# A two-layer block with a routed mixture of experts: the tables that invert the routing get a place and a time of their own, and w2 is loaded at the start

## The diff under test

The tables of all four inversions get places in memory of their own outside w2. The third and fourth table (q = 2 and 3) are multiplied by VectorE, no longer by ScalarE; the first two are multiplied by ScalarE one fold earlier. The third inversion stands ahead of fold 20 (before: 21), the fourth ahead of fold 23 (before: after the last fold). ScalarE scales its half of the tokens in one piece behind fold 3 (before: two pieces, behind folds 5 and 6). w2 is loaded behind w1, at the start. Of the splits of `wt_next` those of experts 0 and 1 are made by VectorE ahead of the slot list, the rest of that work stands behind it, and GpSimd makes none. The four loads of x are issued by two engines in turn, and one warming group of TensorE is shorter.

```diff
-                (arena[:, sq_at:sq_at + 64 * HOT], w2_words[:, 0:64 * HOT], "p (n r) -> p n r", dict(r=128)),
-                (arena[:, last_whole:last_whole + HOT * TILES], w2_words[:, 64 * HOT:(64 + TILES) * HOT],
...
+                (64 * HOT, ((arena, sq_at), (arena, spare), (arena, sq_at), (turn, 0)), "p (n r) -> p n r", dict(r=128)),
+                (TILES * HOT, ((arena, last_whole), (arena, spare + 64 * HOT), (arena, last_whole), (turn, 64 * HOT)),
...
-        INVERT_BEFORE = (2 * CHUNKS + 1, 2 * CHUNKS + 5, 3 * CHUNKS + 3, 4 * CHUNKS)
+        INVERT_BEFORE = (2 * CHUNKS + 1, 2 * CHUNKS + 5, 3 * CHUNKS + 2, 4 * CHUNKS - 1)
+        PARTS_ACT = 2
...
         @block.sync
-            for q in range(XL):
+            for q in range(0, XL, 2):
...
+            sp.dma_start(w2_sb[:, :, :, :], w2).then_inc(ld["w2"], 16)
             sp.dma_start(b2_sb[:, :, :].rearrange("p e c -> p (e c)"), b2.to_broadcast([128, E * C])).then_inc(ld["b2"], 16)
...
-            move(1)
-            sp.wait_ge(slot_ready, INVERT)
-            sp.dma_start(w2_sb[:, :, :, :], w2).then_inc(ld["w2"], 16)
-            for t in range(2, TILES):
+            for t in range(1, TILES):
                 move(t)
...
         @block.gpsimd
-            for e in range(SPLIT_POOL - 1):
-                next_low_of(e)
...
-                if t == SLOT - 1:
-                    next_low_of(SPLIT_POOL - 1)
...
         @block.scalar
+            for q in range(1, XL, 2):
+                at = slice(q * TOK // XL, (q + 1) * TOK // XL)
+                act.dma_start(x0_sb[:, at], x[:, at]).then_inc(ld[f"x{q}"], 16)
...
-                    if (i, s) in ((0, CHUNKS - 1), (1, 0)):
-                        act.wait_ge(trstd_ready, 1)
-                        for w in range(W // 2 + i * W // 4, W // 2 + (i + 1) * W // 4):
...
+                    if (i, s) == (0, J):
+                        act.wait_ge(trstd_ready, 1)
+                        for w in range(W // 2, W):
+                            last = act.activation(xt[:, 1 + w, 0:C], xt[:, 1 + w, 0:C], ACT.Identity, scale=trstd[:, w:w + 1])
+                        last.then_inc(xt_ready, 1)
+                    if n + 2 in INVERT_BEFORE[:PARTS_ACT]:
+                        number_parts(INVERT_BEFORE.index(n + 2))
                     copy_low(n)
...
-            number_parts(INVERT - 1)
-            act.wait_ge(hot_ready, INVERT)
+            act.wait_ge(hot_paired, INVERT)
...
         @block.tensor
-            keep_warm(6, 2)
+            keep_warm(6, 1)
...
             def invert(q):
-                pe.wait_ge(hot_ready, q + 1)
+                if q < PARTS_ACT:
+                    pe.wait_ge(hot_ready, q + 1)
+                else:
+                    pe.wait_ge(hot_paired, q + 1)
...
-            invert(INVERT - 1)
...
         @block.vector
             def hot_numbers(q):
...
+                if q >= PARTS_ACT:
+                    last = dve.tensor_scalar(v[:, :, 0, :], v[:, :, 0, :], cst_col(PART_NO), None, ALU.mult)
+                last.then_inc(hot_paired, 1)
...
+            for e in range(SPLIT_DVE):
+                dve.wait_ge(wt_copied, (e + 1) * J)
+                dve.tensor_copy(wt_next_high[:, e, :, :], wt[:, e, 0:NEXT, :]).then_inc(next_high, 1)
+            for e in range(SPLIT_DVE):
+                dve.wait_ge(next_high, e + 1)
+                dve.tensor_tensor(wt_next_low[:, e, 0:NEXT, :], wt[:, e, 0:NEXT, :], wt_next_high[:, e, :, :],
+                                  ALU.subtract).then_inc(next_low, 1)
 
 
             dve.wait_ge(slot_ready, INVERT)
...
+            for n in range(E * J - WHOLE_DVE, E * J):
+                dve.wait_ge(fold_ready, n + 1)
+                dve.tensor_copy(wt[:, n // J, :, n % J * 128:(n % J + 1) * 128],
...
-            for e in range(SPLIT_POOL, E):
-                dve.wait_ge(next_high_act, e + 1)
+            for e in range(SPLIT_DVE, E):
+                dve.wait_ge(next_high_act, e + 1 - SPLIT_DVE)
```

More of the change, by code:

```diff
@@ L249, in program @@
         w2_sb = sb("w2_sb", [128, E, J, C])
[L250 to L253, removed]
-                (arena[:, sq_at:sq_at + 64 * HOT], w2_words[:, 0:64 * HOT], "p (n r) -> p n r", dict(r=128)),
-                (arena[:, last_whole:last_whole + HOT * TILES], w2_words[:, 64 * HOT:(64 + TILES) * HOT],
-                 "p (n v t) -> p n v t", dict(v=2, t=TILES))))
         b2_sb = sb("b2_sb", [128, E, C])
@@ L282, in program @@
             part(turn, 2 * 2 * KS * 128 + at_hid + INNER + 160 + n * TILES, [TILES]) for n in range(6))
+        hot_rows_sb, hot_nums_sb = (
+            [region[:, at:at + words].bitcast(BF16).rearrange(how, **dims) for region, at in places]
+            for words, places, how, dims in (
+                (64 * HOT, ((arena, sq_at), (arena, spare), (arena, sq_at), (turn, 0)), "p (n r) -> p n r", dict(r=128)),
+                (TILES * HOT, ((arena, last_whole), (arena, spare + 64 * HOT), (arena, last_whole), (turn, 64 * HOT)),
+                 "p (n v t) -> p n v t", dict(v=2, t=TILES))))
         hood_r = part(hood_parts, 0, [2, 2 * KS, 128])
@@ L429, in program @@
         WHOLE_DVE = 2
-        SPLIT_POOL = 3
+        SPLIT_DVE = 2
         BANDS_EARLY = 2
@@ L566, in fold_taps @@
                                    ALU.mult).then_inc(wef_pooled, 1)
[L568 to L571, removed]
             for i in range(PAIRS):
@@ L717, in two_experts @@
                         act.activation(tsd[:, :], tvar[:, :], ACT.Sqrt).then_inc(tsd_out, 1)
-                    if (i, s) in ((0, CHUNKS - 1), (1, 0)):
-                        act.wait_ge(trstd_ready, 1)
-                        for w in range(W // 2 + i * W // 4, W // 2 + (i + 1) * W // 4):
-                            last = act.activation(xt[:, 1 + w, 0:C], xt[:, 1 + w, 0:C], ACT.Identity, scale=trstd[:, w:w + 1])
-                        if i:
-                            last.then_inc(xt_ready, 1)
                     n = nth(i, s)[0]
@@ L731, in two_experts @@
                                        ps[:, a + 1, 0:(KC - KA) * 128].rearrange("p (k i) -> p k i", i=128), ACT.Copy)
-                    if s == CHUNKS - 2 and i + 1 < PAIRS:
+                    if s == J and i + 1 < PAIRS:
                         copy_natural(i + 1)
-                    if n + 1 in INVERT_BEFORE[:-1]:
-                        number_parts(INVERT_BEFORE.index(n + 1))
+                    if (i, s) == (0, J):
[5 more added lines that the diff above has]
+                        number_parts(INVERT_BEFORE.index(n + 2))
                     copy_low(n)
@@ L739, in number_parts @@
                 act.wait_ge(hot_paired, q + 1)
-                v = hot_nums_sb[q % 2][:, :, 0, :]
+                v = hot_nums_sb[q][:, :, 0, :]
                 act.activation(v, v, ACT.Copy, scale=cst_col(PART_NO)).then_inc(hot_ready, 1)
@@ L760, in _ @@
             act.wait_ge(fold_ready, E * J)
-            for e in range(E - 1):
+            for e in range(SPLIT_DVE, E - 1):
                 next_high_of(e)
@@ L982, in two_experts @@
                         natural(i, 4).then_inc(nat_dve, 1)
-                    if s == 3 and i + 1 < PAIRS:
+                    if s == 2 and i + 1 < PAIRS:
                         pool_naturals(i + 1)
                         natural(i + 1, 0).then_inc(nat_dve, 1)
-                    if s == 5 and i + 1 < PAIRS:
+                    if s == 4 and i + 1 < PAIRS:
                         natural(i + 1, 2).then_inc(nat_dve, 1)
@@ L990, in invert @@
             def invert(q):
-                pe.wait_ge(hot_ready, q + 1)
+                if q < PARTS_ACT:
+                    pe.wait_ge(hot_ready, q + 1)
+                else:
+                    pe.wait_ge(hot_paired, q + 1)
                 for n in range(HOT):
-                    last = mm(ps[:, 0, 0:2 * TILES], hot_rows_sb[q % 2][:, n, :], hot_nums_sb[q % 2][:, n, :, :].rearrange("p v t -> p (v t)"),
+                    last = mm(ps[:, 0, 0:2 * TILES], hot_rows_sb[q][:, n, :], hot_nums_sb[q][:, n, :, :].rearrange("p v t -> p (v t)"),
                               q == 0 and n == 0, q == INVERT - 1 and n == HOT - 1)
@@ L1394, in hot_rows @@
             def hot_rows(q):
-                if q >= 2:
-                    dve.wait_ge(slot_ready, q - 1)
-                match(hot_rows_sb[q % 2], 128, row_half, q)
+                if q == 2:
+                    dve.wait_ge(slot_ready, 1)
+                if q == 3:
+                    dve.wait_ge(hoods_stored, 16 * HOOD_STORES)
+                match(hot_rows_sb[q], 128, row_half, q)
             def hot_numbers(q):
-                v = hot_nums_sb[q % 2]
+                v = hot_nums_sb[q]
                 match(v[:, :, 0, :], TILES, tile_half, q).then_inc(hot_tiled, 1)
                 dve.wait_ge(hot_tiled, q + 1)
-                dve.tensor_tensor(v[:, :, 1, :], v[:, :, 0, :],
-                                  pair_half[:, q * HOT:(q + 1) * HOT].unsqueeze(2).to_broadcast([P, HOT, TILES]), ALU.mult).then_inc(hot_paired, 1)
```

(20 more changed lines are left out.)

## The computation

```python
# x: (4, 96, 32, 32); DIM 96, E = 8 experts, INNER = 384, K = 2 chosen for each token
x = x + L0_conv(_gn(x))        # group norm, then the experts below
x = x + L1_conv(_gn(x))        # spectral mixer, not touched by the change

def _expert(x, g, b, W1, B1, DW, BDW, W2, B2):
    xn = (x - mean) / sqrt(var + EPS) * g + b              # over the channels
    h = einsum('bchw,ic->bihw', xn, W1) + B1
    h = depthwise_conv_3x3(h, DW) + BDW
    return einsum('bihw,ci->bchw', gelu(h), W2) + B2
logits = einsum('bchw,ec->behw', x, wg) + bg
vals, idx = top_k(softmax(logits), 2)
out = sum over the two chosen e of vals[e] / vals.sum() * expert_e(x)
```

## Where the time went without the edit

| what | value |
|---|---|
| median of 3 runs (range) | 572.38 us (570.5 to 572.38) |
| the profiled execution: its time, its span | 569.57 us, 567.6 us |
| busy share of TensorE, VectorE, ScalarE, GpSimd | 87%, 68%, 37%, 38% |
| 60 to 80 us (folds): TensorE, VectorE, ScalarE busy, granted clock | 14.52, 17.00, 14.87 us, 0.91 |
| 80 to 104 us (folds, last inversion): the same | 16.20, 11.84, 15.92 us, 0.87 |
| 104 to 130 us (first gathers, w2): the same | 12.91, 12.83, 7.29 us, 0.83 |
| 150 to 250 us (tile loop): the same | 99.77, 72.30, 32.16 us, 1.00 |

### Its profile

One profiled execution on the slowest core, in us unless ns is written; L12 is line 12 of the kernel. 1 busy time (PEld: TensorE's weight loads), 2 busy tenths in 40 slices (PEclk: granted clock), 3 DMA queues, 4 the chain that ended last, 5 costly groups with the idle time before them and its releaser, 6 DMA issues.

```text
span 567.6 us, 10240 instructions
## 1 busy us (share of the span) xinstructions
PE 494.3 (87%) x2815; PEld 430.9 (76%) x2816; DVE 388.0 (68%) x605; ACT 211.0 (37%) x510; POOL 216.8 (38%) x245
## 2 busy tenths in 40 slices
PE   2776776738999999999999999999999996888686
PEld 1565665428999999999999999999999993565543
DVE  4979957546777767777777777777777742954854
ACT  0566756612333333333333333332333322434244
POOL 0412442612444434444343434343444227983000
PEclk9976879877999999999999999999999999889999
DMA  6500960298877676666666666666766445300003
GB/s 176 138 2 5 196 136 1 69 213 189 203 204 203 204 200 200 199 201 200 195 201 198 198 199 199 200 202 177 225 197 200 141 103 186 146 1 0 1 0 111
DMA packets 57679, 85.43 MB, mean 151 GB/s; under 512 B 8324, under 2 KB 48900, under 8 KB 57430
## 3 DMA queue, kind: packets, MB, share of 16 engines
q1 hardware_dynamic: 48964, 49.83, 32.2%
q0 software_dynamic: 7952, 35.23, 21.6%
q10 hardware_dynamic: 738, 0.05, 0.1%
HBM read 42.84 MB, written 10.13 MB: 93 GB/s over the span
## 4 chain that ended last, share of the span: by engine, by line
PE 73%; DVE 10%; ACT 7%; DMA 6%; issue 2%; SPq 1%; POOL 1%; DVEq 0%; ACTq 0%; POOLq 0%
PE ps L894 65%; PE ps L1027 4%; PE ps L963 3%; DMA w_sb<-in_w 2%; ACT wt_parts L710 2%; DMA k_sb<-in_const 2%; DVE arena L1295 1%; ACT wt_parts L727 1%; DVE stats L1265 1%; DMA hood<-hoods,src_idx 1%; DMA mixed<-loop_sb,dst_idx 1%; ACT turn L721 1%; PE ps L1232 1%; DVE hood L1529 1%; DMA tail<-mixed 1%
## 5 line engine op out<-in xcount | busy, mean ns | idle before, releaser
L894 PE MATMUL ps<-wt_parts,hood_parts 128*128 x852 | 186.1, 354 | 11.5 <-issue 10.4
L894 PEld LDWEIGHTS ps<-wt_parts,hood_parts 128*128 128x128 f32 x852 | 144.3, 191 | 13.3 <-issue 13.2
L591 POOL DMA_INDIRECT mixed<-loop_sb,dst_idx x71 | 69.9, 985 | 176.8 <-DVE loop_sb L1482 172.8
L1476 DVE STREAM_TRANSPOSE ps<-hood 128x896 f32<-128x896 f32 x70 | 128.0, 1828 | 13.1 <-DMA hood<-hood 5.8
L774 ACT ACTIVATE loop_sb<-ps 128x384 f32<-128x384 f32 x71 | 34.9, 491 | 224.9 <-PE ps L894 224.9
L1486 DVE COPY loop_sb<-ps 128x384 f32<-128x384 f32 x71 | 39.6, 558 | 71.1 <-PE ps L1027 71.0
L894 PEld LDWEIGHTS ps<-w_sb,loop_sb 128*128 128x128 f32 x426 | 58.6, 191 | 19.6 <-issue 1.0
L894 PE MATMUL ps<-wt_high,hood_parts 128*128 x284 | 72.8, 338 | 0.0
L586 POOL DMA_INDIRECT hood<-hoods,src_idx x48 | 47.4, 988 | 33.2 <-DMA hood<-hood 21.1
L894 PE MATMUL ps<-w_sb,loop_sb 128*128 x426 | 57.2, 270 | 0.7 <-DVE loop_sb L1486 0.7
L894 PE MATMUL ps<-wt_whole,loop_sb 128*128 x142 | 57.3, 484 | 0.0
(11 more groups left out here) (252 smaller groups left out, 652.0 us busy)
## 6 DMA issues: line engine op xcount, KB each, us to landing
hood<-hood SPq DMA_DIRECT2D x188, 112.0 KB
hood<-loop_sb SPq DMA_DIRECT2D x92, 112.0 KB
hoods<-turn SPq DMA_DIRECT2D x4, 1164.0 KB, 17.5
tail<-mixed SPq DMA_DIRECT2D x8, 384.0 KB, 5.3
arena<-in_x SPq DMA_DIRECT2D x4, 384.0 KB, 6.4
w_sb<-in_w SPq DMA_DIRECT2D x1, 1152.0 KB, 11.2
hood<-in_x SPq DMA_DIRECT2D x1, 1152.0 KB, 7.1
out<-hood SPq DMA_DIRECT2D x6, 192.0 KB, 2.1
```

Source lines behind the costliest of these rows:

```text
L591: pool.indirect_dma_start(mixed[:, :], bass.IndirectOffsetOnAxis(ap=dst_idx[:, t:t + 1], axis=0), res[:, t % RING, :], None).then_inc(scat ...
L894: return pe.matmul(o, lhsT, rhs, start=first, stop=last, **more)
L1476: dve.transpose(turned.rearrange("p (k i t) -> p t k i", k=KC, t=QUART), quarters_sb[s % TURN].rearrange("p (t j k) -> p t k j", t=QUART, ...
```

## Forecast, written ahead of the run

The prediction took a serial head of 129 us, then TensorE in the tile loop, as the bound; 10.4 us (slot list) + 4.9 us (w2), about 15 us, perhaps half a microsecond for x, gave 557.5 us, range 553.5 to 563 us.

## Measured

New time over old: 0.9585, so faster.

The kernel after took 546.69 us (median of 4 runs, 545.83 to 551.52), the kernel before beside it 571.44 us (570.36 to 572.38). The ratio is 0.9585 with a 95% interval of 0.9525 to 0.9645: 24.75 us, or 4.2%, faster. That is outside the range of the prediction, on the fast side. The profiled execution took 545.83 us, its span is 544.0 us (before: 567.6 us).

What follows compares the result with a forecast made beforehand.

Steps and rivals of the forecast that it cites:

- The folds would end 6 us earlier: Folds ahead of the slot list: tables multiplied early or by VectorE, plus tokens scaled during ScalarE's waits, save 6 us.
- the first three inversions: In the folds: multiplying their tables early or by VectorE saves 1.5, 2.4 and 2.3 us.
- the fourth: Inversion now ahead of fold 23: it adds 1.2 us to the folds.
- Scaling the tokens in one piece: In the folds: ScalarE scales the tokens while it waits anyway, saving 1 us.
- the loads of x: At the start: two queues for x may add half a microsecond of gain.
- Behind the last fold, VectorE's new work: Up to the slot list, before 7.4 us behind the last fold: one table and two splits take VectorE about 4.5 us.
- w2: 4.9 us: First tiles of the loop: without the load's wait 3.9 us go before tile step 2, faster moves gain another 1 us.
- The rival that the prediction named: Tile loop: 100 us at granted clock 0.83 cost 20 us more, giving 577 us; chance of slower 0.02.

## Looking back

### Why the prediction was too small

The prediction gave 557.5 us, 15 us faster; the kernel after took 546.69 us, 24.75 us faster than the 571.44 us of the kernel before. The direction held, the place held (all of it in the stretch ahead of the steady tile loop), the size did not. Below, "fold n" is ScalarE's copy of chunk n, timed where it starts in the trace; "tile step 2" is TensorE's step with the second tile's product, and "the last tile" the start of the last group that turns `hid`.

**The main cause of the measured gain is that the four inversions of the slot list no longer stand in the chain between the folds with a multiplication by ScalarE ahead of each.** With the old inversions alone put back into the kernel after it took 559.25 us, 12.6 us more, half of the gain. With the new places kept, but ScalarE multiplying every table right ahead of its inversion, it took 556.33 us, 9.6 us more. (By the ratios to the kernel before the two prices are 14.2 and 8.7 us.)

Step by step:

- **The folds would end 6 us earlier; they ended 10.9 us earlier. This is the first step that failed, by its size.** The prediction priced the first three inversions at 1.5, 2.4 and 2.3 us and the fourth at -1.2. Between folds 11, 13, 17, 21 and 23 the traces show 2.8, 3.4, 2.5 and -1.3 us, 7.4 instead of 5.0; with the old inversions put back alone the same stretch took 6.1 us more. The prediction saw the idle times of TensorE and of ScalarE around a multiplication, but priced them too low and gave nothing for the clock. An inversion waits at most 0.73 us now, where it had waited 1.8 to 2.7, and all four run in 1.2 us, where two of the four had taken 2.07 and 2.08 at a granted clock of 0.50. The granted clock from 58 to 90 us rose from 0.86 to 1.00.
- **Scaling the tokens in one piece, and the loads of x, were given 1.5 us together; 3.5 us were gained up to fold 11, and no run shows by what.** In the kernel before with nothing changed but w2, loaded first, and the places of the tables, fold 11 came 1.8 us earlier too, with the old loads of x, the old warming of TensorE and the tokens scaled in two pieces. One step of VectorE took 1.69 to 1.72 us beside GpSimd's work in the three traces with two pieces, and 0.22 us in the five with one. Yet with the two pieces put back the folds came only 0.9 us later, and four other kernels with the one piece had fold 11 0.6 to 1.2 us later than the kernel after as well; so the 1 us that the prediction gave the one piece is not shown. The loads of x, the shorter warming and `natural`, which the change moves one chunk earlier in TensorE's order, were put back in no run of their own. What the two pieces cost was elsewhere: the kernel lost 4.2 us, as VectorE waited 3.30 us for the store of the tokens, since the new fourth table lies in their memory. That dependence was not priced.
- **Behind the last fold, VectorE's new work was expected to leave 4.4 us of gain; it was 6.2 us.** This is the second term that failed by size. The prediction gave the multiplication of a table and the two splits about 4.5 us; they take VectorE 0.52, 1.01 and 1.81 us, 3.3 in all. The splits run beside the fourth inversion and the last fold and end at about 88.2 us, and the steps to the slot list take 1.7 us instead of 3.4, as GpSimd no longer subtracts beside them.
- **w2: 4.9 us, and this term held in its size.** In the kernel before with w2 loaded first and nothing else, the stretch from the slot list to the last tile was 4.85 us shorter: 3.8 us up to tile step 2, where 3.9 were expected, and 1.05 behind it. The kernel was 4.5 us faster. The moves came sooner only from the next tile on; the operands of step 2 stood 18.8 us behind the slot list with and without the load. Put back alone in the kernel after, the late load cost 5.8 us. There TensorE did not wait for w2 itself (it landed in 6.6 us), but the next move came late.
- **GpSimd's splits were given no price; this is the step that was left out.** The stretch behind the slot list shrank by 8.2 us, not 4.9. With the splits put back, and with them VectorE's copies of the last two whole chunks ahead of the slot list, the kernel took 553.90 us, 7.2 us more; no run parts the two. In its trace 3.0 us are lost up to the slot list, about half of them by VectorE's copies, and 4.5 us behind it. GpSimd issues the gathers, and with its subtractions of 1.8 us put back the first two gathers were issued 4.7 and 5.2 us later and the second tile's product started 5.7 us later.

The terms that were too small add up to the error at the last tile: 3.5 - 1.5 up to fold 11, 7.4 - 5.0 at the inversions, 6.2 - 4.4 behind the folds, 8.2 - 4.9 behind the list, together 9.5 us. With the 15.8 us of the prediction's own terms (15.3 and the half microsecond for x) that makes 25.3 us, and the trace has 25.25. That is bookkeeping over two traces: the 2.0 us up to fold 11 have no cause that a run shows. Behind the last tile the trace has 1.6 us less, within the scatter of that stretch (99.1 to 102.2 us in eight traces of the same code).

The four parts, each put back alone, cost 5.8, 4.2, 12.6 and 7.2 us, together 29.8 us, more than the 24.75 us of the whole. By the medians alone that excess is within the noise, but the traces agree: the last tile came 6.3, 4.5, 12.5 and 7.5 us later, 30.8 us against 25.25. So the four are probably not independent. Two places show how: two of GpSimd's three subtractions collide with the gathers only where the slot list comes early, and the tokens hold up the routing only where the fourth table lies in their memory. The prices of w2 and of the tokens are the least sure: the intervals of their ratios overlap that of the kernel after, and they rest on the traces (last tile 6.3 and 4.5 us later).

The rival that the prediction named, a lower granted clock in the loop, did not come: it was 1.00 from 130 to 450 us, 0.99 before.

### What to carry to other kernels

Where two engines hand work back and forth, an operation put between them costs much more than its own length: here 1.26 us of ScalarE cost 1.4 to 3.9 us each time, by the idle time on both sides and, in two of four, by an inversion at half the granted clock. Give it to an engine that has room, or do it one hand-over earlier. When a table gets a new place in memory, ask what must have left that place first: here it tied the routing to a store. And keep an engine that issues the first gathers of a loop free of other work at that moment, also when its busy share (38%) says that it has time.

### What the runs showed of the hardware

A short step of VectorE stretches when GpSimd runs a subtraction beside it. The timeline of the kernel before, at the steps to the slot list:

```profile
102.28 3.60 POOL L570 TENSOR_TENSOR whole_parts<-wt_whole,wt_high 128x768 fp32r<-128x768 f32 x2 [11.95 <-ACT wt_high L744]
...
104.09 1.84 DVE L1443 TENSOR_SCALAR turn<-turn 128x71 f32<-128x71 f32 x1
...
105.97 0.20 DVE L1444 TENSOR_SCALAR turn<-turn 128x71 f32<-128x71 f32 x1
```

The step of 1.84 us ends at 105.93 us, with GpSimd's work (105.88 us); the same kind of step behind it takes 0.20 us. The kernel with the old splits shows it again with 1.70 us, and all steps of the kernel after took 0.19 to 0.23 us there. The Trainium skill, on the page "SBUF — State Buffer", section "Who interferes with whom", states that VectorE in its two-port modes contends with GpSimd for a port pair that they share, and that "Whoever issues first gets the shared pair for the whole instruction". The trace agrees in that the step lasts just until GpSimd's instruction ends; in which mode the step ran no run shows.

The multiplication of a table of 128x1136 bf16 values took 0.52 us on VectorE and 1.25 to 1.29 us on ScalarE. An inversion, 16 bf16 products of 128x142, took 1.19 us at a granted clock of 1.00 and 2.07 at 0.50. The load of w2 (1152 KB) took 11.2 us in the kernel before and 6.6 us in the kernel after with the late load; what made the difference was not tried.
